# Rows of a first graph layer: one 1-MB transfer a stripe in place of two of 512 KB

**Profile.** One profiled execution on the slowest core, in us unless ns is written; L12 is line 12 of the kernel. 1 busy time (PEld: TensorE's weight loads), 2 busy tenths in 40 slices (PEclk: granted clock), 3 DMA queues, 4 the chain that ended last, 5 costly groups with the idle time before them and its releaser, 6 DMA issues.

```text
span 2397.7 us, 42332 instructions
## 1 busy us (share of the span) xinstructions
PE 2193.2 (91%) x13024; PEld 1032.3 (43%) x13122; DVE 1263.6 (53%) x2597; ACT 986.8 (41%) x2089; POOL 593.1 (25%) x588
## 2 busy tenths in 40 slices
PE   4889989998999989999899989999898998999986
PEld 2344344443445434453444534444344543445354
DVE  7951189322982159621794119932398125962147
ACT  5831078212761047410682117711276104741036
POOL 2510044200541024300343004420144102430014
PEclk9999999999999999999999999999999999999998
DMA  8920688118970289315891178801896038931531
GB/s 237 321 97 18 251 261 281 42 36 296 299 229 27 105 301 306 131 44 209 265 314 39 44 272 278 276 27 55 285 301 202 28 133 285 306 117 44 210 141 71
DMA packets 337741, 430.59 MB, mean 180 GB/s; under 512 B 17234, under 2 KB 280404, under 8 KB 323156
## 3 DMA queue, kind: packets, MB, share of 16 engines
q1 hardware_dynamic: 335056, 419.79, 52.6%
q10 hardware_dynamic: 2564, 8.92, 1.2%
HBM read 416.58 MB, written 12.06 MB: 179 GB/s over the span
## 4 chain that ended last, share of the span: by engine, by line
PE 74%; DMA 8%; DVE 8%; issue 5%; ACT 3%; POOL 1%; ACTq 0%; DVEq 0%; POOLq 0%; SPq 0%
PE acc L548 13%; PE side L440 9%; PE acc L503 9%; PE acc L505 9%; PE acc L504 9%; PE acc L451 8%; PE acc L566 7%; DMA pair<-adj 4%; DMA col_ring<-adj 3%; PE side L493 2%; PE side L443 2%; DVE at L1024 1%; PE side L473 1%; PE side L458 1%; ACT gate L800 1%
## 5 line engine op out<-in xcount | busy, mean ns | idle before, releaser
L1414 POOL TENSOR_TENSOR pair<-pair,gate 128x512 f32<-128x512 f32 x256 | 326.4, 1275 | 642.4 <-DVE pair L1023 614.5
L548 PE MATMUL acc<-at,xs 128*64 128x512 f16 x3072 | 389.8, 393 | 41.5 <-DVE xs L1132 33.4
L440 PE MATMUL side<-ident,col_ring 128*128 128x128 f32 x2048 | 337.0, 288 | 93.0 <-DVE at L1024 42.2
L503 PE MATMUL acc<-at,pair 128*128 128x512 f16 (+1 forms) x1024 | 388.3, 379 | 0.0
L504 PE MATMUL acc<-at,pair 128*128 128x512 f16 (+1 forms) x1024 | 388.1, 379 | 0.0
L505 PE MATMUL acc<-at,pair 128*128 128x512 f16 (+1 forms) x1024 | 388.1, 379 | 0.0
L797 ACT ACTIVATE at<-side 128x512 f32 (+1 forms) x512 | 306.0, 598 | 192.6 <-PE side L440 165.3
L440 PEld LDWEIGHTS side<-ident,col_ring 128*128 128x128 f32 x2048 | 217.3, 142 | 381.0 <-issue 204.7
L1024 DVE TENSOR_TENSOR at<-side,at 128x512 f32 (+1 forms) x512 | 350.1, 684 | 0.0
L800 ACT ACTIVATE gate<-side 128x512 f32<-128x512 f32 x512 | 305.1, 596 | 0.1
L451 PE MATMUL acc<-pair,v 128*64 128x512 f32 x1024 | 272.4, 616 | 12.8 <-POOL v L1427 6.6
(11 more groups left out here) (172 smaller groups left out, 2160.5 us busy)
## 6 DMA issues: line engine op xcount, KB each, us to landing
col_ring<-adj SPq DMA_DIRECT2D x512, 256.0 KB, 5.0
row_ring<-adj SPq DMA_DIRECT2D x128, 512.0 KB, 5.6
ht<-adj SPq DMA_DIRECT2D x128, 512.0 KB, 5.6
pair<-adj SPq DMA_DIRECT2D x56, 1024.0 KB, 5.9
row_ring<-adj SPq DMA_DIRECT2D x24, 1024.0 KB, 6.1
col_ring<-adj SPq DMA_DIRECT2D x16, 1024.0 KB, 6.3
ht<-adj SPq DMA_DIRECT2D x16, 1024.0 KB, 6.0
xs<-adj SPq DMA_DIRECT2D x16, 512.0 KB, 5.0
```

Of the source, the lines that this page charges most:

```text
L440: mm = nc.tensor.transpose(turn[:, q % 2, t * P:(t + 1) * P], col_ring[:, q, t, :], ident[:, :])
L503: nc.tensor.matmul(out_c, hi, at_q(0, j, c), start=start, stop=False)
L548: mm = nc.tensor.matmul(acc[g * C:(g + 1) * C, home, :], xs[:, i, part_ * C:(part_ + 1) * C], at[:, h, i, c:c + W], start=(first and n == ...
L1414: nc.gpsimd.tensor_tensor(k, k, gate[:, 0, :], ALU.mult).then_inc(k_done[q], 1)
```

**Old kernel.**

| what | value |
| --- | --- |
| median of 3 runs | 2409.74 us |
| profiled execution, its own time | 2399.49 us |
| its span, first to last instruction | 2397.7 us |
| TensorE matmul busy | 2193.2 us (91%) |
| VectorE busy | 1263.6 us (53%) |
| ScalarE busy | 986.8 us (41%) |
| GpSimd busy | 593.1 us (25%) |
| mean granted TensorE clock | 0.989 of full speed |
| moved by DMA, mean | 430.59 MB, 180 GB/s |
| DMA packets | 337741, of them 280404 under 2 KB |

**Computes.**

```python
def L0(x, W, U, w_scale):                    # W = adj
    Ws = 0.5 * (W + swapaxes(W, -1, -2))     # rows and columns of adj
    K = Ws * sigmoid(U @ U.T)[None]
    d = rsqrt(maximum(K.sum(-1), 1e-12))
    K = K * d[:, :, None] * d[:, None, :]
    return w_scale * einsum('bnm,bmc->bnc', K, x)

x = layernorm(x + L0(x, adj, U, w_scale))    # then three more layers:
# L1: three GCN products with adj and an output projection; L2: adj^T (x W) + b;
# L3: adj x + x, projection, row norm, masked batch norm, relu
```

**Change tried.** The rows of a stripe are fetched by one transfer of 1 MB with 8-KB runs, issued right behind the first column block (behind the second in the first stripe of a graph), and one semaphore a slot tells that they are there. The transfer waits until all four pieces of the slot's last stripe have been added, and the addition of every piece waits for the whole.

```diff
-        row_in = sems("row_in", Q)
+        row_in = sems("row_in", KP)
@@
-            def row_half(b, i, s, g):
-                sp.dma_start(row_slot(s)[:, g * 2 * W:(g + 1) * 2 * W],
-                             adj[bass.ds(b, 1), bass.ds(i * P, P), g * 2 * W:(g + 1) * 2 * W]
-                             .rearrange("a p c -> p (a c)")).then_inc(row_in[s * KP + g], 16)
+            def row_stripe(b, i, s):
+                sp.dma_start(row_slot(s), adj[bass.ds(b, 1), bass.ds(i * P, P), :]
+                             .rearrange("a p c -> p (a c)")).then_inc(row_in[s], 16)
@@ blocks
                     sp.wait_ge(turned[q], n + OPEN)
                     col_block(b, i, q)
-                    if q % 2 == 0:
+                    if q == 0:
                         if rows_wait:
-                            for k in (q, q + 1):
-                                sp.wait_ge(row_used[k], n - 1 + OPEN)
-                        row_half(b, i, s, q // 2)
+                            for used in row_used:
+                                sp.wait_ge(used, n - 1 + OPEN)
+                        row_stripe(b, i, s)
@@ first stripe of a graph
                 for q in range(Q):
                     col_block(b, 0, q)
-                    if q % 2 == 0:
-                        row_half(b, 0, 0, q // 2)
+                    if q == 1:
+                        row_stripe(b, 0, 0)
@@ VectorE, unit
-                dve.wait_ge(row_in[s * KP + q // 2], (b * TP + jj + 1) * 16)
+                dve.wait_ge(row_in[s], (b * TP + jj + 1) * 16)
```

**Predicted.** Computation was taken to set the stripe loop's pace, with DMA nearly full. Adding 12 us of idle TensorE (0.1 us over some 120 stripes) to 2409.7 us, plus under 1 us per exposed opening stripe, it forecast 2422 us, between 2402 and 2446 us.

**After the run.** Change in run time: +0.98%.

The kernel became slower: 2432.41 us median (2430.81 to 2433.23, 4 runs) against 2407.15 us (2402.89 to 2414.91, 4 runs) of before, a ratio on record of 1.0098 with a 95% interval of 1.0076 to 1.012 (the quotient of the two medians is 1.0105, within it). The profiled execution took 2432.8 us, its span is 2430.9 us.

A forecast was written before the change was run, and what follows sets the result against it.

The forecast's parts named there:

- Computation sets the pace, so an efficient transfer has little to win: First layer's stripe loop: a stripe takes about 6.8 us, paced by computation although DMA is 97% busy; little to gain.
- The second column block has less than a microsecond in hand and lands some 0.5 us later: Each stripe's second column block queues behind 1 MB of rows instead of 512 KB, landing some 0.5 us later.
- The whole rows take 6.1 to 6.6 us, just in time: The first addition needs the stripe's whole rows: expected to land in 6.1 to 6.6 us, with 6.7 us available.
- The last column block gains: A stripe's last column block loses the half transfer of rows ahead of it in the queue; no size given.
- The opening stripe of a graph adds under 1 us where it is exposed: First stripe of each graph: its rows now queue behind two column blocks, adding under 1 us where exposed.
- 0.1 us a stripe, 12 us in all: Idle TensorE time left after slack and spreading in the stripe loop: 0.1 us a stripe over some 120 stripes, 12 us.
- The strongest way to the other side: 8-KB runs remove half of at most 2.56 us idle TensorE per 72 us: about 2396 us; chance of faster 0.15.

**Why the prediction was right in direction and too small in size.**

**Main cause.** The megabyte of rows stands whole in the queue ahead of the stripe's second column block, and that block comes too late: TensorE's waits for column blocks rose from 11.9 to 26.0 us, every one of them after the change before the second block, and in 84 stripes of the loop these waits (16.3 us) account for the time over the usual 6.76 us (16.7 us). These stripes hold 15.9 of the 25.7 us that the loop lost; 8.5 us more lie in the first graph, where the waits explain a part. With the old 4-KB half transfers put back, but both issued at that same place, the kernel took 2447.28 us (1.0137 of before) and waited 36.0 us, with no wait for rows at all; with only the second half moved one block earlier it took 2429.0 us (1.0054) and the waits moved to the block behind that half; with the rows spread as quarters behind all four blocks it took 2410.52 us (0.9983) and waited 5.2 us. The wait follows the rows' place in the queue. A slower kernel was not the likeliest outcome that was named: it had a chance of 0.40, and a time within half a per cent 0.45.

The Trainium skill, "DMA: Bandwidth & Descriptors", section on queues, rings and completion order, says that on each DMA engine descriptors of a queue are consumed in ring order. The landings here fit this: the median landing of the block behind the rows rose from 5.24 to 5.61 us, while that of the block ahead of them fell from 4.47 to 3.31 us.

**Computation sets the pace, so an efficient transfer has little to win: right.** The undisturbed stripe takes 6.76 us before and after.

**The second column block has less than a microsecond in hand and lands some 0.5 us later: right.** Its landing rose by 0.37 us in the median, by 0.5 us in the mean (5.21 to 5.72 us), and the median time between landing and use fell from 0.69 to 0.44 us. In the stripe that this was read from, where the block's transposes start at 364.76, it had landed at 363.98: it had 0.78 us in hand, and it was not this transfer that released the transposes, as TensorE was busy until then.

**The whole rows take 6.1 to 6.6 us, just in time: right in the middle, and the tail was not thought of.** The median was 6.2 us. Yet 20 times the rows came late, and VectorE waited 14.3 us that it had not waited before. These waits fall in stripes in which the block behind the rows is late by as much or more, so they are mostly the same delay seen at another engine. With the rows as two halves issued together, making every addition wait for both halves instead of its own gave 2457.43 us instead of 2447.28 us, with intervals that overlap.

**The last column block gains: right.** Its median landing fell from 5.43 to 4.08 us and its waits, 11.1 us before, are gone.

**The opening stripe of a graph adds under 1 us where it is exposed: not contradicted.** From the first transposes of the first stripe to those of the third, the eight graphs took 142.4 us together, against 141.2 us before, while single graphs moved by up to 1.8 us either way.

**0.1 us a stripe, 12 us in all: the step that failed, by its size.** The loop lost 25.7 us over the 112 stripes from the third of each graph on, 0.23 us each. I took the shift of a median and let most of it vanish in slack. But with 0.69 us in hand in the median, and next to nothing in the slowest tenth of stripes (0.07 us), a shift turns stripes that were just in time into late ones: 28 of 84 stripes were over by more than 0.1 us, up to 1.5 us, instead of 6. And a late stripe is not made up for, because computation has no spare time in the next one. Hence a forecast of 2422 us, where 2432.41 us were measured; 12 us of loss forecast, 25.3 us measured between the medians.

**The strongest way to the other side, that 8-KB runs cut the DMA work: present, but not able to win.** One transfer of 1 MB with 8-KB runs was about 0.7% better than two of 512 KB with 4-KB runs at the same place and with the same wait for all the rows (1.0098 of before against 1.0166). So the single transfer with its longer runs gave back part of what its place in the queue cost. The idle time of TensorE that this way was priced from, 2.56 us in 72 us, was too large: in that stretch 35 products of line 443 are listed for 42 of their weight loads, so seven records are missing. The Trainium skill, "Perfetto Trace Analysis", section DMA Optimizations, names both halves of this: larger transfers use the memory's bandwidth better, and splitting may let some of them start sooner, which it says of DMA engines that are generally idle. In this kernel the DMA engines were 97% busy in a stretch of the loop, and still the arrival of one block weighed more than the gain of the larger transfer.

**What to carry to other kernels.**

In this kernel the price of a larger transfer was paid by the small one behind it on the same queue. Before merging, look up that one's time from landing to use, in its slowest tenth and not in its median (0.07 us against 0.69 us here). In a loop paced by computation on tight buffers, try the large stream spread evenly between the small ones: here four quarters halved the waits that two halves left, though the time did not measurably fall. The larger transfer was better than two halves at the same place, but not good enough to pay for that place. And a median latency that falls (5.0 to 4.7 us here) can go with more waiting, if the one transfer that is due soonest behind the large one lands later.

**What the runs showed of the hardware.**

The gain of long runs depended on how the transfers were bunched. In the stripe loops a packet of 4 KB took 187 ns in the mean in the kernel before, so two took 373 ns, against 364 ns for one of 8 KB in the changed kernel: 2%. With both halves issued together a 4-KB packet took 207 ns, so two took 415 ns, and the 8-KB run saves 12%. In the median a 4-KB packet took 159 ns in both kernels, and one of 8 KB took 309 ns, so the difference lies in the slow packets. Rows in 2-KB packets, one quarter behind each block, took 98 ns a packet, 393 ns for 8 KB, and the kernel was not slower for it.

The busy time of TensorE can't be compared between these pages. The pages of before and after have for the same products:

```profile
L443 PE MATMUL side<-ur,ul 128*128 128x512 bf16 x414 | 158.2, 382 | 0.0
```

```profile
L442 PE MATMUL side<-ur,ul 128*128 128x512 bf16 x512 | 196.3, 383 | 0.0
```

The page of before lists 414, all others 512 on that line's counterpart; 98 records of before are missing. So the loss was read from waits and from the starts of the transposes, not from busy time.
